# Routed expert weights of an attention-plus-MoE layer: split into two bf16 parts per tile by ScalarE and VectorE instead of once, ahead of time, through DRAM

## The edit

The 64 jobs, their tile `spl` and the DRAM copies `sru` and `srd` are gone. The routed weights are laid out as rows of 4,096 f32; for each of the 39 tiles the two indirect DMAs gather f32 rows (again 2 MB each) into `rsu` and `rsd`, and tokens SU and SD split them in four pieces of 128x1024 each: ScalarE copies the high part, VectorE subtracts for the low part. The gather of tile i+1 waits for the split of tile i instead of its matmuls. `rsu` lies over the f32 blocks `wsf` and `rsd` over places 4 and 5 of the split dense blocks, both used only once the first-use splits are done. Until step 136 the dense blocks have six places instead of four, afterwards four; their splits at first use come one step earlier from step 24 on. The first routed tile stands 6 half steps later.

```diff
@@ -13,13 +13,13 @@
 EPS = 1e-5
 TC = 2048
 NT = 16
-NW = 4
+NW = 6
 NF = 4
...
 NM = 256
 NI = 39
 NSLOT = NI * 128
-HR0 = 2
+HR0 = 8
 HTAIL = 58
 
 
@@ -59,6 +59,16 @@
     return NA_STEPS + (m - NA_STEPS) % 40
 
 
+def wslot_of(m):
+
+    return m % NW if m < NA_STEPS + 40 else (m - NA_STEPS - 40) % 4
+
+
+SLOT = [wslot_of(m) for m in range(NM)]
+
+PREV = [max([x for x in range(m) if SLOT[x] == SLOT[m]], default=-1) for m in range(NM)]
+
+
 def ln_sequence():
     seq = [("A", t) for t in range(4)]
@@ -93,9 +103,7 @@
 
     for m in range(3, NM):
         if first_use(m):
-            put(max(2 * (m - 2), 0), ("W", m))
-    for n in range(64):
-        put(16 + (31 * n) // 8, ("J", n))
+            put(max(2 * (m - 2), 0) if m < 24 else 2 * (m - 3), ("W", m))
 
     for c in range(4):
         h0 = 48 * c + 16
@@ -150,7 +158,12 @@
     put(ho + 30, ("RM",))
     put(ho + 31, ("RT3",))
     put(ho + 33, ("G", 0), ("G", 1))
-    put(ho + 38, ("GU", 0), ("GD", 0))
+    put(ho + 46, ("GU", 0))
+    put(ho + 50, ("GD", 0))
+    put(ho + 52, ("SU", 0, 0), ("SU", 0, 1))
+    put(ho + 53, ("SU", 0, 2), ("SU", 0, 3), ("GU", 1))
+    put(ho + 57, ("SD", 0, 0), ("SD", 0, 1))
+    put(ho + 58, ("SD", 0, 2), ("SD", 0, 3), ("GD", 1))
 
     hr = 2 * NA_STEPS + 80
     for i in range(NI):
@@ -161,11 +174,17 @@
         if i + 2 < NI:
             put(b + 3, ("G", i + 2))
         if i + 1 < NI:
-            put(b + 3, ("GU", i + 1))
+            put(b + 3, ("SU", i + 1, 0), ("SU", i + 1, 1))
+            put(b + 4, ("SU", i + 1, 2), ("SU", i + 1, 3))
+        if i + 2 < NI:
+            put(b + 4, ("GU", i + 2))
         put(b + 4, ("D", i))
         put(b + 5, ("YE", i))
         if i + 1 < NI:
-            put(b + 5, ("GD", i + 1))
+            put(b + 5, ("SD", i + 1, 0), ("SD", i + 1, 1))
+            put(b + 6, ("SD", i + 1, 2), ("SD", i + 1, 3))
+        if i + 2 < NI:
+            put(b + 6, ("GD", i + 2))
     hc = hr + 240 - HTAIL + 4
     for k in range(16):
         t = (12 + k) % 16
@@ -228,8 +247,6 @@
         return nc.dram_tensor(name, list(shape), dt, kind="Internal").ap()
 
     sblk = scr("sblk", [64, 128, 2048])
-    sru = scr("sru", [1024, 8192])
-    srd = scr("srd", [1024, 8192])
@@ -273,9 +290,17 @@
         widx = at("widx", region(160), 40, I32)
         ids = at("ids", region(160), 40, I32)
 
-        wsf = at("wsf", region(NF * 4096), NF * 1024, F32)
-        wb = at("wb", region(NW * 4096), NW * 2048, BF16)
-        spl = at("spl", region(8192), 4096, BF16)
+        rf = region(NF * 4096)
+        wsf = at("wsf", rf, NF * 1024, F32)
+        rsu = at("rsu", rf, 4096, F32)
+        rw = region(NW * 4096)
+        wb = at("wb", rw, NW * 2048, BF16)
+
+        r5 = region(8192)
+        assert r5 == rw + 24576
+        vst = at("vst", r5, 4096, BF16)
+        rt = at("rt", r5, 2048, F32)
+        rsd = at("rsd", rw + 16384, 4096, F32)
 
         r1 = region(32768)
         xaT = at("xaT", r1, 16384, BF16)
@@ -440,39 +464,20 @@
         def qk_head(w, l, head):
             return qk_v[0:64, w, l, :, head, :]
 
-        def item_src(x):
-            if x[0] == "W":
...
-            e, q = x[1] // 8, x[1] % 8
-            return wru[e, q] if q < 4 else wrd[e, q - 4]
-
-        def item_tile(x):
-
-            return (wb, 2048 * (x[1] % NW)) if x[0] == "W" else (spl, 2048 * (x[1] % 2))
-
-        def job_dst(n):
-            e, q = n // 8, n % 8
-            t = sru if q < 4 else srd
-            return t[128 * e:128 * e + 128, :].rearrange("p (l q f) -> p l q f", l=2, q=4)[:, :, q % 4, :]
-
         def wslot(q):
             return wsf[:, 1024 * (q % NF):1024 * (q % NF) + 1024]
 
...
                 elif kind == "M":
-                    m = tok[1] + NW - 1
-                    if tok[2] == 0 and m < NM and not first_use(m):
-                        E.wait_ge(t_w, m - NW + 1)
+
+                    m = PREV.index(tok[1] - 1) if tok[2] == 0 and tok[1] and tok[1] - 1 in PREV else NM
+                    if m < NM and not first_use(m):
+                        E.wait_ge(t_w, PREV[m] + 1)
                         block_stored(E, first_step(m))
-                        if first_use(m - NW):
-                            block_stored(E, m - NW)
-                        E.dma_start(out=wb[:, 2048 * (m % NW):2048 * (m % NW) + 2048],
-                                    in_=sblk[step_block(m)]).then_inc(s_w[m % NW], 16)
+                        if first_use(PREV[m]):
+                            block_stored(E, PREV[m])
+                        E.dma_start(out=wb[:, 2048 * SLOT[m]:2048 * SLOT[m] + 2048],
+                                    in_=sblk[step_block(m)]).then_inc(s_w[SLOT[m]], 16)
@@ -631,19 +637,14 @@
             rows_max = E.to_reg(1023)
             for tok in ORDER:
                 kind = tok[0]
-                if kind in ("W", "J"):
-                    q = PLACE[tok]
-                    tile, o = item_tile(tok)
+                if kind == "W":
+                    m, q = tok[1], PLACE[tok]
+                    o = 2048 * SLOT[m]
                     E.wait_ge(a_hi, q + 1)
-                    E.tensor_tensor(tile[:, o + 1024:o + 2048], wslot(q), tile[:, o:o + 1024],
+                    E.tensor_tensor(wb[:, o + 1024:o + 2048], wslot(q), wb[:, o:o + 1024],
                                     ALU.subtract).then_inc(g_lo, 1)
                     E.wait_ge(g_lo, q + 1)
-                    if kind == "W":
-                        E.dma_start(out=sblk[step_block(tok[1])], in_=tile[:, o:o + 2048]).then_inc(
-                            s_ws[tok[1] % NW], 16)
-                    else:
-                        E.dma_start(out=job_dst(tok[1]), in_=tile[:, o:o + 2048].rearrange(
-                            "p (l f) -> p l f", l=2)).then_inc(s_st[tok[1] % 2], 16)
+                    E.dma_start(out=sblk[step_block(m)], in_=wb[:, o:o + 2048]).then_inc(s_ws[SLOT[m]], 16)
@@ -665,18 +666,21 @@
                 elif kind in ("GU", "GD"):
                     i = tok[1]
                     E.wait_ge(v_id, 1)
-                    if i == 0:
-                        E.wait_ge(t_s, 64)
-                        stored(E, 62)
-                        stored(E, 63)
                     if kind == "GU":
                         if i:
-                            E.wait_ge(t_u, i)
-                        dst, src, s = rwu, sru, s_gu
+                            E.wait_ge(v_su, 4 * i)
+                        else:
+                            E.wait_ge(g_lo, len(ITEMS))
+                        dst, src, s = rsu, wru, s_gu
                     else:
                         if i:
-                            E.wait_ge(t_d, 2 * i)
-                        dst, src, s = rwd, srd, s_gd
+                            E.wait_ge(v_sd, 4 * i)
+                        else:
+                            E.wait_ge(t_w, NA_STEPS + 40)
+                            for m in range(NA_STEPS + 40 - NW, NA_STEPS + 40):
+                                if SLOT[m] >= 4:
+                                    block_stored(E, m)
+                        dst, src, s = rsd, wrd, s_gd
                     off = bass.IndirectOffsetOnAxis(ap=widx[:, i:i + 1], axis=0)
                     E.indirect_dma_start(out=dst[:], out_offset=None, in_=src, in_offset=off,
                                          bounds_check=rows_max, oob_is_err=False).then_inc(s, 16)
...
-                E.wait_ge(s_gu, 16 * (i + 1))
+                E.wait_ge(v_su, 4 * i + 4)
...
             def routed_down(i):
-                E.wait_ge(s_gd, 16 * (i + 1))
+                E.wait_ge(v_sd, 4 * i + 4)
                 E.wait_ge(v_rl, i + 1)
                 for hf in range(2):
                     bank = (p5, p6)[hf]
@@ -1205,6 +1209,16 @@
                     if tok[2] == 1:
                         i = tok[1]
                         bank7(tok, xgT[:, 2048 * (i % 2) + 1024:2048 * (i % 2) + 2048], p7b[:])
+                elif kind == "SU":
+                    n = 4 * tok[1] + tok[2]
+                    o = 1024 * tok[2]
+                    E.wait_ge(a_su, n + 1)
+                    E.tensor_sub(rwu[:, 4096 + o:5120 + o], rsu[:, o:o + 1024], rwu[:, o:o + 1024]).then_inc(v_su, 1)
+                elif kind == "SD":
+                    n = 4 * tok[1] + tok[2]
+                    o = 1024 * tok[2]
+                    E.wait_ge(a_sd, n + 1)
+                    E.tensor_sub(rwd[:, 4096 + o:5120 + o], rsd[:, o:o + 1024], rwd[:, o:o + 1024]).then_inc(v_sd, 1)
                 elif kind == "U":
                     i = tok[1]
                     E.wait_ge(a_rt, i + 1)
@@ -1240,17 +1254,13 @@
         @block.scalar
         def _(E):
             def split_hi(x):
-                q = PLACE[x]
-                tile, o = item_tile(x)
+                m, q = x[1], PLACE[x]
                 E.wait_ge(s_f[q % NF], 16 * (q // NF + 1))
-                if x[0] == "J":
-                    if x[1] >= 2:
-                        stored(E, x[1] - 2)
-                elif x[1] >= NW:
```

(68 more changed lines are left out.)

## What the kernel has to compute

```python
xn = layernorm(x)                       # x: (2, 8192, 1024)
x = x + attn(xn) + ffn(xn)

# attn: per token, 16 heads of 64 attend to each other
qkv = xn @ w_qkv.T
attn = softmax(einsum('bnhd,bngd->bnhg', q, k) * 64 ** -0.5)
o = einsum('bnhg,bngd->bnhd', attn, v)
o = swapaxes(o, 1, 2).reshape(b, n, d) @ w_proj.T + b_proj

# ffn: 8 experts (512 wide), two per token, and a shared one (2048 wide)
topk_idx, topk_w = route(x)             # sigmoid, 2 groups, 1 group kept, 2 experts
h = einsum('th,eih->tei', x, up_weights)
r2 = maximum(h, 0) ** 2
routed = einsum('tei,ehi,te->th', r2, down_weights, cw)
sh = maximum(x @ shared_up_weight.T, 0)
shared = (sh * sh) @ shared_down_weight.T
```

## The kernel as it stood

| | |
|---|---|
| time, median of 3 runs | 2194.14 us (2190.72 to 2207.55) |
| profiled execution, its own time | 2190.08 us |
| its span, slowest core | 2188.4 us (cores 2167.8 to 2188.4) |
| granted TensorE clock of the cores, mean | 0.967 to 0.974 |
| busy: PE, DVE, ACT, POOL | 1984.8, 845.6, 594.8, 570.7 us |
| DMA packets | 434.81 MB, mean 199 GB/s |

### Its profile

The page is one execution under the profiler, slowest core; times in us unless marked ns, Lnnn a source line. Parts: engine busy times, 40 slices in busy tenths (PEclk is TensorE's granted clock), DMA queues, the critical chain, the costliest instruction groups (busy, mean ns, idle before and its releaser), DMA issues.

```text
span 2188.4 us, 38667 instructions; the slowest of 8 cores (2167.8 to 2188.4 us)
## 1 busy us (share of the span) xinstructions
PE 1984.8 (91%) x14426; PEld 1085.5 (50%) x14426; DVE 845.6 (39%) x1414; ACT 594.8 (27%) x1279; POOL 570.7 (26%) x425
## 2 busy tenths in 40 slices
PE   3968889888888898879899999999999999999997
PEld 1433444454454444424355565565565665665443
DVE  3234775676576448746023211112321111123332
ACT  2334434444444345512122211111221111122100
POOL 2545113112211245567512111111211111112220
PEclk9989999999999999989999999999999999999999
DMA  7699659847954986779863535354634453442797
GB/s 186 200 250 297 192 163 245 252 137 193 289 201 151 249 259 201 204 253 302 264 235 107 175 107 201 119 180 126 241 97 164 133 206 135 149 160 95 266 302 260
DMA packets 158136, 434.81 MB, mean 199 GB/s; under 512 B 56440, under 2 KB 56696, under 8 KB 155896
## 3 DMA queue, kind: packets, MB, share of 16 engines
q1 hardware_dynamic: 118064, 294.39, 44.0%
q0 software_dynamic: 39888, 137.94, 19.3%
HBM read 426.46 MB, written 135.79 MB: 257 GB/s over the span
## 4 chain that ended last, share of the span: by engine, by line
PE 62%; DMA 10%; DVE 9%; issue 6%; ACT 5%; SPq 4%; POOL 3%; DVEq 0%; ACTq 0%; POOLq 0%
PE p L701 20%; PE p L702 19%; PE p L703 19%; SPq L552 3%; ACT e_sb L1326 3%; DMA xs<-xrow 3%; PE p L799 2%; DVE phl L1033 2%; POOL wb L638 2%; DMA wb<-sblk 2%; DMA wsf<-wrd 2%; DMA wsf<-wblk 1%; DVE ats L1009 1%; DVE phl L1030 1%; DMA xa<-x_att 1%
## 5 line engine op out<-in xcount | busy, mean ns | idle before, releaser
L638 POOL TENSOR_TENSOR spl<-wsf,spl 128x1024 bf16<-128x1024 f32 x64 | 149.5, 2337 | 454.3 <-ACT spl L1253 453.9
L701 PE MATMUL p<-wb,hT 128*128 128x512 bf16 x512 | 198.0, 387 | 30.9 <-POOL wb L638 26.3
L701 PE MATMUL p<-xgT,rwu 128*128 128x128 bf16 x1248 | 211.0, 219 | 1.2 <-DVE xgT L1040 1.2
L703 PE MATMUL p<-xgT,rwu 128*128 128x128 bf16 x1248 | 211.0, 219 | 0.0
L702 PE MATMUL p<-xgT,rwu 128*128 128x128 bf16 x1248 | 211.0, 219 | 0.0
L701 PE MATMUL p<-xaT,wb 128*128 128x512 bf16 x512 | 200.9, 392 | 10.2 <-DVE vst L973 5.1
L702 PE MATMUL p<-xaT,wb 128*128 128x512 bf16 x512 | 200.0, 391 | 0.0
L703 PE MATMUL p<-xaT,wb 128*128 128x512 bf16 x512 | 199.4, 389 | 0.0
L702 PE MATMUL p<-wb,hT 128*128 128x512 bf16 x512 | 197.7, 386 | 0.0
L703 PE MATMUL p<-wb,hT 128*128 128x512 bf16 x512 | 197.5, 386 | 0.0
L701 PE MATMUL p<-xrT,wb 128*128 128x512 bf16 x512 | 197.1, 385 | 0.0
(11 more groups left out here) (184 smaller groups left out, 3807.6 us busy)
## 6 DMA issues: line engine op xcount, KB each, us to landing
wb<-sblk SPq DMA_DIRECT2D x192, 512.0 KB
wsf<-wblk SPq DMA_DIRECT2D x64, 512.0 KB, 8.6
sblk<-wb POOLq DMA_DIRECT2D x64, 512.0 KB, 8.0
ysc<-yst SPq DMA_DIRECT2D x39, 512.0 KB
wsf<-wru SPq DMA_DIRECT2D x32, 512.0 KB, 7.9
sru<-spl POOLq DMA_DIRECT2D x32, 512.0 KB, 8.6
wsf<-wrd SPq DMA_DIRECT2D x32, 512.0 KB, 7.8
srd<-spl POOLq DMA_DIRECT2D x32, 512.0 KB, 8.7
```

Source lines behind the costliest of these rows:

```text
L638: E.tensor_tensor(tile[:, o + 1024:o + 2048], wslot(q), tile[:, o:o + 1024], ALU.subtract).then_inc(g_lo, 1)
L701: E.matmul(dst, a_h, b_h, start=first, stop=False)
L703: return E.matmul(dst, a_l, b_h, start=False, stop=stop)
```

## Forecast, written ahead of the run

Until about 1,200 us TensorE is fed, not full, with DMA and GpSimd loaded by jobs; afterwards TensorE is always busy. Gains of 25, 20, 7 and 8 sum to 60; 2,194 - 60 + 6 gives 2,140 us, range 2,095 to 2,183.

## On the chip

Faster: a run takes 3.4% less time than it did.

The changed kernel takes 0.966 of the time before (95% interval 0.9591 to 0.9729): 2,121.7 and 2,122.1 us against a median of 2,193.9. A second measurement on another chip gave 0.969 (0.965 to 0.9729), 2,122.95 us. The prediction was 2,140 us.

A forecast was written before the change was run, and what follows sets the result against it.

The forecast's parts named there:

- The start, 25 us: First full stretch, 100 to 200 us: about 8 jobs' transfers gone, 8.4 MB at 265 GB/s, 32 us, of which 25 taken.
- The attention stage: Between the early stretch and about 1,000 us: only 7 us of row waits and part of 8 us for clock.
- 7 us of row waits: TensorE's waits for normalised rows, 41.7 us in all, partly between the two stretches: 7 us more taken back there.
- a share of 8 us for the clock: Clock lost around TensorE's waits in the stretches up to about 1,200 us: gives back about 8 us.
- The dense steps around 1,000 us, 20 us: TensorE waits 26.3 us for GpSimd's dense splits; no jobs between, six places and an earlier start take back 20.
- The splits per tile, 6 us: Routed tiles: added ScalarE copies and VectorE subtractions fit, with some late evacuations; 6 us charged.
- The durations: Per routed tile: eight ScalarE copies of about 1.01 us, eight VectorE subtractions of 1.38 us; VectorE about two thirds busy.
- The rival of the prediction: Routed tiles: late gathers hold ScalarE and VectorE, evacuations late, 2 us per tile, 78 us, about 2,212; slower 0.07.

## Afterwards

### Why the prediction was right, and where its terms missed

**The main cause.** The kernel gains because the 64 jobs that split the routed weights ahead of time are gone. With the jobs alone taken out, and the routed tiles reading already split dense weights of the same size, the time was 0.961 of before, 85 us less (91 by the medians). The 67 MB of the jobs' transfers, put back alone, cost 57 us; their casts and subtractions, put back alone, 39 us. The sum is above 85, within the noise of the ratios, and the traces show an overlap in the dense steps around 1,000 us, where either alone costs 20 to 22 us and both together 26.5. The changed kernel gives 16 to 23 us back for splits per tile and ends at 0.966 to 0.969. The prediction said faster, 2,140 us within 2,095 to 2,183; 2,122 was measured. Its cause, the jobs that are gone, was right. That its number came within 18 us is partly luck: it took the gain of the attention stage some 30 us too small and the cost of the splits per tile 10 to 17 us too small, and these two misses partly cancel.

**The start, 25 us, held.** The prediction took the jobs' bytes in the stretch from 100 to 200 us, where the DMA engines were busy all the time, and divided them by the 265 GB/s of that stretch: 8.4 MB, 32 us, of which it took 25. The trace has seven loads and six stores of jobs issued in that stretch, 6.8 MB and about 26 us, so the discount hid a count that was too high. The first exponential starts 25.8 us earlier. That it is mostly the transfers is shown: with them alone the first exponential starts at 219.0 us, with the splits alone at 202.3, with neither at 194.6 and with both at 223.4.

**The attention stage was the term that failed.** The prediction gave it 7 us of row waits and a share of 8 us for the clock. It is 44.7 us shorter (690.4 to 645.7). Of these 33.0 are idle time and 11.7 the busy time of the same 4,652 matmuls at a granted clock of 0.97 instead of 0.95. The rows of waits before and after in this stage show where the idle time was; before:

```profile
PE p L701 <- DVE pts L1022: 38.5, 22, 3.9
PE p L799 <- ACT xrow L1270: 17.3, 4, 6.2
```

After:

```profile
PE p L705 <- DVE pts L1026: 24.2, 15, 3.9
...
PE p L803 <- ACT xrow L1280: 1.1, 2, 0.8
```

The waits for `pts` (the transposed exponentials), which VectorE copies at the end of the exponential chain, have no term in the prediction: none of the jobs' instructions is on VectorE, and none is named as releaser. In part they were the jobs': with the jobs' splits alone put back, these waits were 43.7 us in the whole run, with the transfers alone 24.9, and without either 23.6. The cause shows in the trace: 13 VectorE operations of this stage ran beside a GpSimd subtraction and took 20.9 us longer than their like (shown further on, with the hardware). The waits for normalised rows (`xrow`), put at 7 us, fell by 16.2 in this stage.

**The dense steps around 1,000 us, 20 us, had about the right size for the jobs, and not for the whole change.** In the changed kernel this stage is 10.9 us shorter, with 74 more matmuls in it. The waits for GpSimd's dense splits, 26.3 us, fell to 1.4. But another wait of 13.0 us stands in their place, for the first evacuation of `xb`, which VectorE does behind the router's work. With the jobs alone taken out, the stretch from the last exponential to the first routed down matmul is 26.5 us shorter (210.0 to 183.5). Reading this wait as one for GpSimd's time was half true: with the jobs' splits alone put back it was 12.0 us, and with their transfers alone 24.1 us, as the loads of the dense blocks came late. What the six places and the earlier start add was not resolved.

**The splits per tile, 6 us, were mis-sized.** The durations were right: casts of 1.04 and 1.05 us against 1.01, subtractions of 1.24 us against 1.38, VectorE busy for 127 of 200 us against two thirds. The expectation that they fit, with some late evacuations, was not. They cost 16 to 23 us, and the late operation is VectorE's copy of the transposed tokens `xgT`. In VectorE's order two subtractions of `rwd` stand right ahead of it. One tile in the changed kernel, in order of time:

```profile
1432.14 2.36 DVE L1221 TENSOR_TENSOR rwd<-rsd,rwd 128x1024 bf16<-128x1024 f32 x2
...
1433.48 0.38 PE L707 MATMUL p<-xrT,wb 128*128 128x512 bf16 x1
1434.41 0.68 DVE L1044 COPY xgT<-p 128x1024 bf16<-128x1024 bf16 x1
...
1435.57 0.22 PE L705 MATMUL p<-xgT,rwu 128*128 128x128 bf16 x1 [1.71 <-DVE xgT L1044]
```

TensorE has nothing left at 1,433.9 us and starts again at 1,435.6, after the copy. This happened in 24 tiles, 24.4 us in all, 15 of them with only about 0.5 us; without the splits per tile the wait was 2.7 us in one tile, and the routed stage was 23.1 us shorter. That the splits per tile cost this is shown; that it is exactly this order is argued from the trace. The 21 tiles that stand 4 half steps behind the one before have the copy of `yst` and two subtractions between the half step and the copy of `xgT`, and TensorE waited in every one of them, 18.2 us; the 17 that stand 5 behind have two there as well, with the copy of `yst` and the first pair half a step earlier, and it waited in three. In four of the 24 tiles, with 8.6 us of the wait, one of the last five VectorE operations ahead of the copy was also stretched beside a GpSimd instruction, so the order does not account for all of it. The run that moved the second pair of subtractions half a step back did not settle it: in those 21 tiles it left the two subtractions ahead of the copy as they were, it delayed the gather behind the moved pair, and it became 33 us slower. An order with the copy first and the gather in time was not tried.

**The rival of the prediction**, gathers that land late and hold up ScalarE, did not happen in the changed kernel. It came with that half step: ScalarE then waited 34.6 us for gathers of `rsd`, and the kernel went from 2,123 to 2,156 us.

### What to carry to other kernels

Work on an engine with idle time is priced by what it stands ahead of, in its own order and on a path that it shares with others: the jobs' splits ran in idle time of GpSimd and ScalarE and still cost 39 us, and the splits per tile left VectorE idle for a third of the time and cost about 20. Background transfers are not free where the average DMA share is below 1 either; 67 MB cost 57 us, 16 of it in the attention stage, whose share was 0.71. Before a split or a gather is moved in such an order, find the operation right behind it that the bottleneck waits for, and the buffer that it frees, in every spacing that the order has: an edit that moves it in the tiles that did not wait tests nothing.

### What the runs showed of the hardware

VectorE's operations were stretched by GpSimd's. The same tile operations of the exponential chain, minimum, median and maximum in ns, in the kernel before and then in the changed one:

```profile
L1033 DVE SCALAR_TENSOR_TENSOR phl<-e_sb,ats,phl x256: 335/344/2175, 226.1 to 916.3; 128x128 bf16<-128x128 f32 x128
```

```profile
L1037 DVE SCALAR_TENSOR_TENSOR phl<-e_sb,ats,phl x256: 343/347/354, 200.3 to 845.8; 128x128 bf16<-128x128 f32 x128
```

An operation of 0.34 us took up to 2.18 us when jobs ran; with the jobs' transfers alone the longest was 354 ns, with their splits alone 2,175 ns. In the attention stage of the kernel before, 13 VectorE operations took over 0.1 us more than the median of their like, 21.0 us in all, and with the splits alone again 13, 20.9 us; without jobs and with the transfers alone there were none. Each of the 13 ran while a GpSimd subtraction (2.1 us) was under way and ended 0.15 to 0.56 us after it. One of them, the first of these four, took 2.10 us; it began 0.17 us behind the GpSimd subtraction:

```profile
418.93 2.12 POOL L638 TENSOR_TENSOR spl<-wsf,spl 128x1024 bf16<-128x1024 f32 x1 [8.17 <-ACT spl L1253]
419.10 2.89 DVE L1033 SCALAR_TENSOR_TENSOR phl<-e_sb,ats,phl 128x128 bf16<-128x128 f32 x4
```

The routed stage of the changed kernel shows the same, where GpSimd adds the bias: the subtraction that begins 0.18 us behind it takes 3.38 us instead of 1.22.

```profile
1502.11 2.48 POOL L653 TENSOR_TENSOR xb<-xb,bias_sb 128x1024 f32<-128x1024 f32 x1
...
1502.29 3.38 DVE L1221 TENSOR_TENSOR rwd<-rsd,rwd 128x1024 bf16<-128x1024 f32 x1
```

This is what the Trainium skill states in "SBUF — State Buffer", section "Who interferes with whom": a VectorE instruction with two SBUF inputs contends with a GpSimd instruction that reads SBUF, and the one that comes second waits for the whole instruction. The runs agree, with 2,175 ns against 344 and the ends of the 13 operations right behind those of the GpSimd ones. The longer VectorE time, 20.7 us for the same 861 instructions, is nearly all in those 13, and nearly the 20.4 us by which the attention stage grew with the jobs' splits alone; ScalarE's casts of 1.04 us in that chain were not separated from it.
